# A state-space mixer layer with a transposed y, doubled B and C columns, and a re-ordered 3.5-slot pipeline

### Which function is being tuned?

```python
h = (x - mu) * rsqrt(var + 1e-06) * ln_w + ln_b
zxbcdt = h @ W_in                                  # z 256, xs 256, B 32, C 32, dt 4
xs, Bc, Cc = silu(...), rope(silu(...)), rope(silu(...))
dt = softplus(zxbcdt[..., -NHEADS:] + dt_bias)     # 4 heads of 64
Xc = xh * dt[..., None];  a = dt * A
M = (Cc @ Bc.T) * exp(segsum(a))                   # causal, per head
y = M @ Xc + xh * D                                # what the chunked form sums to
y = y * silu(z)
y = y * rsqrt(mean(y * y, -1) + 1e-06) * rms_w
return x + y @ W_out
```

### What does the change do?

- W_in gets its B and C columns doubled, with the members of each rotation pair swapped in the copies, so that B and C come as 128 rows each. One multiplication by a table rotates them, and the score matmul sums the products. The matmul with the turn matrix and the addition go.
- The projection is split into an x part (tokens on partitions) and a z part (channels on partitions).
- y comes out transposed: x * dt is the stationary operand (64 columns a head), the decay-weighted scores are the moving one, two heads on the two halves of one bank. x * D is added by matmuls with a diagonal matrix per head.
- The gate is one multiplication of 128x512. The squares are summed by matmuls with a column of ones, and the norm's factor is applied in the residual addition; rms_w is folded into W_out once. The transposes of y are gone.
- The decay of the second tile's columns from the first tile's tokens comes as a bias of the exponential (the carry), not as a further matmul into the same bank. The scaled triangles R are made by ScalarE, four columns of 128 a tile, and not by GpSimd; the residual's X + normed X moves from VectorE to ScalarE.
- Each operation is a step of its own in MIXER_ORDER; six slots, not four, are unrolled ahead of the loop.

```diff
+    pair = np.arange(DS)
+    pair[:DS // 2] ^= 1
+    b_cols, c_cols = 2 * DI + np.arange(DS), 2 * DI + DS + np.arange(DS)
+    s_cols = np.concatenate([np.arange(2 * DI), b_cols, b_cols[pair], b_cols, b_cols[pair], c_cols, c_cols[pair],
+                             c_cols[pair], c_cols, 2 * DI + 2 * DS + np.arange(MH)])
...
+        MIXER_ORDER = (("xup", 1), ("exx", 1), ("y", 2), ("mean", 3), ("zp", 1), ("stats", 0), ("silux", 1),
+                       ("yr", 3), ("r", 1), ("rstd", 0), ("resid", 3), ("seg0", 1), ("ezz", 1), ("bcr", 1),
+                       ("l0", 1), ("gate", 2), ("l1", 1), ("siluz", 1), ("G", 1), ("sxt", 1), ("norm", 0), ("gm", 1),
+                       ("T", 0), ("seg1", 1), ("hT", 0), ("sq", 2), ("m0", 1), ("dtp", 0), ("dt1", 0), ("l2", 1),
+                       ("u", 0), ("bcp", 0), ("eb", 0), ("xp", 0), ("m1", 1), ("dt2", 0), ("out", 2), ("dt3", 0),
+                       ("bcs", 0), ("ssq", 2))
...
+        def dve_s_const(dve):
+            for h in range(MH):
+                dve.tensor_scalar(DID[:, h, :], ident[:, :], d_quarter[:, h:h + 1], None,
+                                  ALU.mult).then_inc(S["s_const"], 1)
+            for k in range(2):
+                dve.tensor_scalar(W["s_wout"][:, k * P:(k + 1) * P], W["s_wout"][:, k * P:(k + 1) * P],
+                                  W["cols"][:, 4 + k:5 + k], None, ALU.mult).then_inc(S["s_const"], 1)
...
+        def act_s_xup(act, b):
+            act.wait_ge(S["s_rstd"], b.n * RSTD_STEPS + RSTD_STEPS)
+            act.wait_ge(S["s_normed"], b.n * 2 + 2)
+            for t in range(NT):
+                act.activation(X[:, xtile(b, t)], X[:, xtile(b, t)], ACT.Identity, scale=rs_x[:, b.m, 0, t:t + 1],
+                               bias=rs_x[:, b.m, 1, t:t + 1]).then_inc(S["s_xup"], 1)
...
+        def pe_s_bcp(pe, b):
+            pe.wait_ge(S["s_hT"], b.n + 1)
             wait(pe, S["s_bcs"], b.n)
             for i in range(2):
+                mm = pe.matmul(bank[BC_BANK][:, i * T:(i + 1) * T],
+                               W["s_win"][:, 2 * DI + i * P:2 * DI + (i + 1) * P], HT[:, b.m, 0:T],
                                start=True, stop=True)
             mm.then_inc(S["s_bc"], 1)
...
+        def pe_s_xp(pe, b):
+            pe.wait_ge(S["s_hT"], b.n + 1)
+            wait(pe, S["s_silu_x"], b.n)
+            for t in range(NT):
+                mm = pe.matmul(bank[X_BANK][:, t * DI:(t + 1) * DI], HT[:, b.m, t * P:(t + 1) * P],
+                               W["s_win"][:, DI:2 * DI], start=True, stop=True)
+            mm.then_inc(S["s_x"], 1)
...
+        def pe_s_zp(pe, b):
+            pe.wait_ge(S["s_hT"], b.n + 1)
+            wait(pe, S["s_silu_z"], b.n)
+            for k in range(2):
+                mm = pe.matmul(bank[Z_BANK][:, k * T:(k + 1) * T], W["s_win"][:, k * P:(k + 1) * P],
+                               HT[:, b.m, 0:T], start=True, stop=True)
+            mm.then_inc(S["s_z"], 1)
...
+        def dve_s_bcr(dve, b):
+            dve.wait_ge(S["s_bcs"], b.n + 1)
+            wait(dve, S["s_g"], b.n)
+            dve.tensor_tensor(BCR, BCS, W["c_rope_s"][:, :], ALU.mult).then_inc(S["s_bcr"], 1)
...
+        def dve_s_silux(dve, b):
+            dve.wait_ge(S["s_ex"], b.n + 1)
+            wait(dve, S["s_y"], done(b, 2, 1))
+            dve.scalar_tensor_tensor(SX[:, b.m, :, :].rearrange("p t c -> p (t c)"), EX, 1.0, bank[X_BANK][:, :],
+                                     ALU.add, ALU.mult).then_inc(S["s_silu_x"], 1)
...
+        def dve_s_sxt(dve, b):
+            dve.wait_ge(S["s_silu_x"], b.n + 1)
+            dve.wait_ge(S["s_dt2"], b.n * DT_STEPS + 13)
+            wait(dve, S["s_y"], done(b, 2, 1))
+            heads = lambda ap: ap[:, b.m, :, :].rearrange("p t (h c) -> p (t h) c", h=MH)
+            dve.tensor_tensor(heads(SXT), heads(SX), DTV[:, b.m, :].unsqueeze(2).broadcast_to([P, NT * MH, MP]),
+                              ALU.mult).then_inc(S["s_sxt"], 1)
+        def act_s_r(act, b):
+            act.wait_ge(S["s_dt2"], (b.n + 1) * DT_STEPS)
+            wait(act, S["s_seg"], b.n * 4)
+            for t, dst in enumerate((R0, R1)):
+                for h in range(MH):
+                    act.activation(dst[:, h * P:(h + 1) * P], W["c_upto"][:, 0:P], ACT.Identity,
+                                   scale=AD[:, b.m, t * MH + h:t * MH + h + 1]).then_inc(S["s_r"], 1)
+        def pe_s_seg0(pe, b):
+            pe.wait_ge(S["s_r"], (b.n + 1) * 2 * MH)
+            wait(pe, S["s_l"], b.n * L_STEPS)
+            pe.matmul(bank[L_BANK[0]][:, :], W["c_after"][:, :], R0, start=True, stop=True).then_inc(S["s_seg"], 1)
+            wait(pe, S["s_gm"], issued("G", "seg0", b))
+            wait(pe, S["s_dt1"], issued("dtp", "seg0", b) * 2 - 1)
+            pe.matmul(bank[G_BANK][:, CARRY_COLS], W["c_after"][:, :], AD[:, b.m, 0:MH], start=True,
+                      stop=True).then_inc(S["s_seg"], 1)
+            pe.matmul(bank[L_BANK[1]][:, :], ones[:, :], R1, start=True, stop=True).then_inc(S["s_seg"], 1)
+        def pe_s_seg1(pe, b):
+            pe.wait_ge(S["s_l"], b.n * L_STEPS + 1)
+            pe.matmul(bank[L_BANK[0]][:, :], W["c_after"][:, :], R1, start=True, stop=True).then_inc(S["s_seg"], 1)
+        def act_s_l0(act, b):
             wait(act, S["s_m"], b.n * 2)
+            act.wait_ge(S["s_seg"], b.n * 4 + 1)
+            act.activation(by_head(L0)[:, :, 0:P], by_head(bank[L_BANK[0]][:, :]), ACT.Exp).then_inc(S["s_l"], 1)
+        def act_s_l1(act, b):
+            act.wait_ge(S["s_seg"], b.n * 4 + 2)
+            wait(act, S["s_l"], b.n * L_STEPS)
+            act.activation(carry[:, :], bank[G_BANK][:, CARRY_COLS], ACT.Copy).then_inc(S["s_carry"], 1)
+            act.wait_ge(S["s_carry"], b.n + 1)
+            act.wait_ge(S["s_seg"], b.n * 4 + 3)
+            for h in range(MH):
+                act.activation(L0[:, h * T + P:(h + 1) * T], bank[L_BANK[1]][:, h * P:(h + 1) * P], ACT.Exp,
+                               bias=carry[:, h:h + 1]).then_inc(S["s_l"], 1)
+        def act_s_l2(act, b):
+            act.wait_ge(S["s_seg"], b.n * 4 + 4)
+            act.activation(L1, bank[L_BANK[0]][:, :], ACT.Exp).then_inc(S["s_l"], 1)
...
         def pe_s_y(pe, b):
...
+            pe.wait_ge(S["s_m"], (b.n + 1) * 2)
+            pe.wait_ge(S["s_sxt"], b.n + 1)
+            pe.wait_ge(S["s_const"], MH + 2)
+            wait(pe, S["s_gate"], b.n)
+            for k in range(2):
+                rows = lambda i: slice(i * MP, (i + 1) * MP)
+                at = lambda t: slice(k * T + t * P, k * T + (t + 1) * P)
+                head_of = lambda ap, t, i: ap[:, b.m, t, (2 * k + i) * MP:(2 * k + i + 1) * MP]
+                for i in range(2):
+                    h = 2 * k + i
+                    pe.matmul(bank[YM_BANK][rows(i), k * T:(k + 1) * T], head_of(SXT, 0, i), M0[:, h * T:(h + 1) * T],
+                              start=True, stop=False, skip_group_check=True)
+                for i in range(2):
+                    h = 2 * k + i
+                    pe.matmul(bank[YM_BANK][rows(i), at(1)], head_of(SXT, 1, i), M1[:, h * P:(h + 1) * P],
+                              start=False, stop=False, skip_group_check=True)
+                for t in range(NT):
+                    for i in range(2):
+                        mm = pe.matmul(bank[YM_BANK][rows(i), at(t)], head_of(SX, t, i), DID[:, 2 * k + i, :],
+                                       start=False, stop=True, skip_group_check=True)
         def dve_s_gate(dve, b):
+            dve.wait_ge(S["s_silu_z"], b.n + 1)
+            wait(dve, S["s_out"], b.n)
+            wait(dve, S["s_square"], b.n)
+            dve.tensor_tensor(YG, bank[YM_BANK][:, :], SZ[:, b.m, :], ALU.mult).then_inc(S["s_gate"], 1)
+        def act_s_sq(act, b):
+            act.wait_ge(S["s_gate"], b.n + 1)
+            wait(act, S["s_ssq"], b.n)
+            act.activation(YQ, YG, ACT.Square).then_inc(S["s_square"], 1)
+        def pe_s_out(pe, b):
+            pe.wait_ge(S["s_gate"], b.n + 1)
+            wait(pe, S["s_resid_added"], b.n * 2)
+            wait(pe, S["s_hT"], issued("T", "out", b))
+            for t in range(NT):
+                for k in range(2):
+                    mm = pe.matmul(bank[T_BANK][:, T + t * P:T + (t + 1) * P],
+                                   YG[:, k * T + t * P:k * T + (t + 1) * P], W["s_wout"][:, k * P:(k + 1) * P],
+                                   start=(k == 0), stop=(k == 1), skip_group_check=True)
+            mm.then_inc(S["s_out"], 1)
+        def pe_s_ssq(pe, b):
+            pe.wait_ge(S["s_square"], b.n + 1)
+            wait(pe, S["s_mean"], b.n)
+            wait(pe, S["s_hT"], issued("T", "ssq", b))
+            for t in range(NT):
+                at = SSQ_COLS.start + t
+                for k in range(2):
+                    mm = pe.matmul(bank[T_BANK][:, at:at + 1], YQ[:, k * T + t * P:k * T + (t + 1) * P],
```

(228 more changed lines are left out.)

260 lines of the change are left out of this document (57 added, 203 removed).

### Where does the old version spend its time?

The page is one execution under the profiler, slowest core; times in us unless marked ns, Lnnn a source line. Parts: engine busy times, 40 slices in busy tenths (PEclk is TensorE's granted clock), DMA queues, the critical chain, the costliest instruction groups (busy, mean ns, idle before and its releaser), DMA issues. The chain is left out here.

```text
span 1992.3 us, 39305 instructions
## 1 busy us (share of the span) xinstructions
PE 1734.2 (87%) x12560; PEld 1176.3 (59%) x12560; DVE 1188.6 (60%) x2841; ACT 665.4 (33%) x1330; POOL 571.7 (29%) x1075
## 2 busy tenths in 40 slices
PE   2687888899999979999979888983899999799999
PEld 1455555566666646766745655662566666467766
DVE  3555555677777724344358888872677777344442
ACT  1244444445455542122112222220255455321121
POOL 3111111232322202222145555544232322122221
PEclk9688888999999989999967787675699999799999
DMA  5433343332322300000000000001233322000000
GB/s 166 117 99 99 108 111 105 99 88 79 88 80 83 87 8 1 1 0 0 0 0 1 0 0 0 0 0 32 77 86 81 85 80 79 1 6 11 5 11 11
DMA packets 105513, 98.93 MB, mean 50 GB/s; under 512 B 41241, under 2 KB 90137, under 8 KB 105148
## 3 DMA queue, kind: packets, MB, share of 16 engines
q1 hardware_dynamic: 75820, 90.08, 16.2%
q10 hardware_dynamic: 29584, 7.47, 1.8%
HBM read 69.06 MB, written 27.26 MB: 48 GB/s over the span
## 5 line engine op out<-in xcount | busy, mean ns | idle before, releaser
L548 ACT ACTIVATE PR<-bank 128x512 f32<-128x512 f32 x576 | 341.6, 596 | 373.9 <-PE bank L650 239.0
L382 DVE TENSOR_REDUCE NM<-bank 128x2 f32<-128x512 f32 x384 | 257.7, 684 | 56.5 <-PE bank L650 55.1
L646 PE MATMUL bank<-w_c_masks,w_c_identb 128*128 128x256 bf16 x768 | 219.0, 285 | 32.4 <-DMA q_tile<-NMT 22.6
L1066 PE MATMUL bank<-w_e_w,q_tile 128*128 128x128 f32 x2048 | 245.7, 278 | 0.0
L1066 PEld LDWEIGHTS bank<-w_e_w,q_tile 128*128 128x128 f32 x2048 | 233.5, 192 | 14.5 <-issue 14.5
L1041 PE MATMUL bank<-HT,w_e_w 128*128 128x512 f32 x512 | 233.2, 604 | 0.0
L1053 ACT ACTIVATE q_tile<-bank,w_e_b 128x512 f32<-128x512 f32 x128 | 87.9, 687 | 384.6 <-PE bank L1041 384.6
L1089 POOL TENSOR_TENSOR X<-X,YE 128x512 f32 (+1 forms) x64 | 81.0, 1266 | 372.7 <-DVE YE L1078 372.7
L1078 DVE TENSOR_TENSOR YE<-bank,OH 128x512 f32<-128x512 f32 x64 | 44.3, 692 | 221.4 <-PE bank L1066 221.4
L714 PE MATMUL bank<-PR,VP 128*32 128x256 f32 (+1 forms) x3072 | 169.8, 340 | 1.4 <-ACT PR L548 1.4
L653 PE MATMUL bank<-w_c_masks,w_c_identb 128*128 128x512 bf16 x384 | 154.1, 401 | 18.3 <-DVE NM L382 18.3
(11 more groups left out here) (185 smaller groups left out, 2892.9 us busy)
## 6 DMA issues: line engine op xcount, KB each, us to landing
q_tile<-q_dram SPq DMA_DIRECT2D x96, 288.0 KB
k_tile<-k_dram SPq DMA_DIRECT2D x288, 96.0 KB
q_dram<-parts SPq DMA_DIRECT2D x144, 64.0 KB, 2.0
k_dram<-parts SPq DMA_DIRECT2D x144, 64.0 KB, 2.0
a_dram<-QKVG ACTq DMA_DIRECT2D x16, 384.0 KB, 4.9
RT<-a_dram SPq DMA_DIRECT2D x48, 128.0 KB, 2.6
w_e_w<-e_w SPq DMA_DIRECT2D x2, 1024.0 KB, 5.9
out<-X SPq DMA_DIRECT2D x8, 256.0 KB, 2.3
```

Of the source, the lines that this page charges most:

```text
L382: dve.tensor_reduce(NM[:, b.m, h:h + 3:2, 1], src[:, :].rearrange("p (h k) -> p h k", h=2), AX.X, ALU.max, negate=True).then_inc(S["score_ ...
L548: act.activation(PR[:, u % PR_RING, :], bank[ST_BANK[u % 2]][:, :], ACT.Exp, scale=SCALE).then_inc(S["exps_done"], 1)
L646: pe.matmul(dst[:, :].rearrange("p (h t) -> p h t", h=2)[:, :, full * P:(full + 1) * P], identb[:, :], mask[:, 0:2, :], start=True, stop=F ...
L1066: mm = pe.matmul(dst[:, t * P:(t + 1) * P], HID[e % 2][:, i, t * P:(t + 1) * P], W["e_w2"][:, c * P:(c + 1) * P], start=False, stop=(i == ...
```

### How fast was the old version?

| | |
|---|---|
| median of three runs | 1995.29 us (1988.42 to 2000.63) |
| profiled execution, its own time | 1994.11 us |
| its span in the trace | 1992.3 us |
| TensorE / VectorE busy in the span | 1734.2 us (87%) / 1188.6 us (60%) |
| ScalarE / GpSimd busy in the span | 665.4 us (33%) / 571.7 us (29%) |
| mean granted TensorE clock | 0.896 |

### Faster or slower?

New time over old: 0.9292, so faster.

The changed kernel takes 1847.73 us (1847.2 to 1858.97, three runs) against 1995.29 us: a ratio of 0.9292, 95% interval 0.9262 to 0.9322. Its profiled execution has a span of 1845.4 us and a mean granted TensorE clock of 0.939 (before: 0.896). Nearly all of the 147.6 us (1995.29 - 1847.73) comes from the mixer: from its first transposes to its last residual addition it takes 346 us in the trace before (1006.4 to 1352.6) and 201 us in the one after (1006.1 to 1207.3). The length of a slot is read from TensorE's timeline (start, duration, operation, idle time before it and what ended it): the transposes of the normed input of the second and of the sixteenth batch, first in the trace before, then in the one after.

The account below looks back on a forecast made before the run. TensorE and VectorE were taken to fill the mixer's 20 us slots; with TensorE at 15 to 16 us, a slot becomes about 15.5 us, 4.5 us less in 16 to 19 slots, 72 to 85 us: 1915 us (1875 to 1955).

Parts of the forecast that it names:

- only the mixer matters: Whole kernel: only the mixer changes, some 340 us of the span.
- TensorE and VectorE fill its slots: Mixer's 20 us slots: TensorE busy 45.0 and VectorE 41.0 of 50 us, about 18.0 and 16.4 us a batch.
- both had to get lighter: Mixer slots: a gain needs less work on both TensorE and VectorE; work moved to ScalarE costs little.
- the 64-wide halves of y run side by side: Mixer's y matmuls: if halves pair like attention's narrow tiles, y with D takes 4 to 5 us, against 6.1 for y.
- VectorE's share: VectorE in a mixer slot: about 5 us of 16.4 us a batch goes, leaving about 12.
- TensorE stays at about 15 to 16 us at the same clock: TensorE per mixer batch: from about 18.0 us to 15 to 16 us, at the granted clock of 0.74.
- somewhat less if shorter waits raise the clock: TensorE per mixer batch: below 15 to 16 us if shorter waits raise its clock; no size given.
- the slot as long as TensorE's work: Mixer slot: about 15.5 us, with TensorE at about 15 to 16 us; 4.5 us less a slot.
- the 80 us forecast for all: Whole gain: 4.5 us less in each of 16 to 19 mixer slots, 72 to 85 us, giving 1915 us.
- The way that was named to the slower side: Mixer: y halves run serially and one-buffer banks stall slots to 22 us, about 2030 us; slower by over 1%: 0.05.
- VectorE's product at 1353 ns: VectorE in the mixer: the gate's in-place product, counted as costing 2.6 us a batch.

Follow-up runs that it names:

- the kernel with the padded VectorE: Changed kernel with two more VectorE multiplications of 128x512 per slot behind the gate, results unread: 1861.75 us, a slot of 13.2 us.

### Why was the forecast on the right side and too small?

The forecast was 1915 us (1875 to 1955), faster; 1847.73 us was measured, a gain of 148 us and not 80.

Right: only the mixer matters (it went from 346 to 201 us), TensorE and VectorE fill its slots, and both had to get lighter. For the last of these there are runs of the old kernel. With R (the scaled triangles) made by ScalarE instead of GpSimd, which shortens VectorE's work, it took 1994.5 us; with TensorE's wait filled by five extra matmuls, 2001.1 us; with both edits, 1968.9 us (ratio 0.9905, interval 0.9873 to 0.9937). With the gate's product, the residual's copy and the scaling of y done on 8 columns only, so that VectorE alone had less to do, it took 1970 us where 1895 was expected. Also right in kind: the 64-wide halves of y run side by side (3.2 us a batch with the D term, 4 to 5 was the estimate), and VectorE's share was estimated at 12 us a batch and is 10.5.

The step that failed was the one that sized TensorE: "TensorE stays at about 15 to 16 us at the same clock". The work was sized well in total: 15.5 us at a clock of 0.74 is 11.5 us at full clock (an estimate by plain scaling), and 11.3 us were measured. But the clock is no property of the work. It had been 0.74 because of the order: TensorE finished the segment sums of a slot, had too little to do until ScalarE's exponentials and VectorE's weighted scores were ready, waited for these (13.2 us in nine slots, up to 2.1 us), and then ran at 1.2 GHz, most often for some ten microseconds. That stretched the matmuls before the next segment sums, and so closed a loop of about 20 us, beside VectorE's own stream of about the same length. The new order lays other batches' matmuls between the pieces of this loop, the wait for the weighted scores is gone (0.7 us a slot for the normed input is left), and the clock is 1.00. The forecast allowed for "somewhat less if shorter waits raise the clock", but gave it no price and gave the order none. It also made the slot as long as TensorE's work, though before the slot was some 2 us longer than the 18.0 us that TensorE was busy; that came true only because the new order took the waiting out.

The main cause of the 148 us is therefore two things of about equal size. The changed operations in the old order took 1922.4 us, with a slot of 17.1 us, a wait of 2.24 us for the weighted scores and a clock of 0.90: 71 us for the lighter work (against 1993.0 us for the kernel before on that chip). That this is near the 80 us forecast for all is chance: TensorE was busy for 13.1 us of that slot (38.4 of 50 us) and waited for nearly all of the rest, where the forecast had 15.5 us of work at a clock of 0.74. The order of the change took the other 75 us (one run of the old order, which also needed two more waits on TensorE): 17.1 to 12.0 us a slot, with the waits gone and the clock at 1.00. How much of these 75 us is wait and how much is clock was not separated by a run; in that slot the two waits sum to 3.9 us, and somewhat over 3 us at half speed cost some 1.7 us (an estimate from the granted clock by microsecond), together 5.6 us against the 5.1 us won. Whether the order alone would have helped the old operations was not run; with the wait filled, and TensorE's clock at 0.90, the old kernel's slot was still 20.7 us and TensorE waited for VectorE, which speaks against it.

The way that was named to the slower side, halves of y one after the other and stalls on single buffers, did not come about: 80 matmuls of 392 ns each filled only 12.5 us, and the slot fell to 12.0 us.

A term that the forecast took at face value: VectorE's product at 1353 ns. It took so long only because GpSimd made R at the same time. With R on ScalarE it took 422 ns. So a part of what the change takes from VectorE is time lost beside GpSimd, not work.

### What carries over to other kernels?

A mean clock of 0.74 in a stage that shows TensorE 90% busy is to be looked at by the microsecond: if it is two levels, find the wait in front of the fall and what order would fill it, and size new TensorE work at both levels. When two engines are full at once, test single edits with care: each can measure as nothing and still be half of the gain. Before counting an operation's time as work, look at what GpSimd does in the same microseconds.

### What did the runs show of the hardware?

A VectorE product of two SBUF operands, 128x256, took 1353 ns beside GpSimd's 128x1024 operation and 422 ns without it; cut to 8 columns it still took 654 ns on average beside it, where the addition to X on 8 columns in the same kernel took 167 ns. A thirty-second part of the columns took half of the time: that is how waiting looks, and not a shared rate. The Trainium skill, "SBUF — State Buffer", section "SBUF: two separate sides", says that VectorE and GpSimd share a port pair as "an exclusive lock, not a bandwidth split"; these numbers agree.

TensorE's clock fell to its 1.2 GHz level behind short waits, but their length alone does not tell when. In the kernel before it fell behind a wait of 2.02 us and, one slot earlier, behind one of 1.07 us. In the changed kernel with the old order it fell behind the 2.24 us and not behind the 1.64 us of the same slot. In the kernel with the padded VectorE, from the third batch on, waits of 2.01, 1.96, 2.04 and 2.04 us for the normed input were each followed by some four microseconds at that level; another wait of 2.04 us and the shorter ones (0.7 to 1.8 us) were not. What tells them apart was not settled.
